# Closing sums of the last chunk: GpSimd halves block 2 as well, and the last columns go through the tower's first layer as 112 and 16

## The diff under test

In the last chunk block 2 is closed as block 3 is: after its last add for block 2, and ahead of its adds for block 3, GpSimd adds sums 2 and 3 onto 0 and 1, and VectorE adds those to its own two sums and the two to each other. The ReLUs wait for the new counts. `h1`'s products over z1 are split at column 112 (`HEAD`), the samples of the first seven chunks, in place of 124; they come before the column sums of the last chunk's blocks 0 to 2, and the last chunk's 16 columns are copied and multiplied together after block 3. `KEEP_WARM` goes from (4, 2, 1) to (3, 1, 1).

```diff
-HEAD = BC - GATHERS
+HEAD = BC - ROWS
-KEEP_WARM = (4, 2, 1)
+KEEP_WARM = (3, 1, 1)
+LAST_OF_BLOCK = [max(j for j, banks in enumerate(ADDS[LAST]) if BANKS_LAST[banks[0]][2] == k) for k in range(BLOCKS)]
@@ gpsimd
+            def halve_last(k):
+                wait_added(ADDS_BEFORE[LAST] + LAST_OF_BLOCK[k])
+                s = sum_scaled(LAST, k)
+                nc.gpsimd.tensor_tensor(s[:, 0:2], s[:, 0:2], s[:, 2:4], ALU.add).then_inc(last_halved, 1)
                 for j in range(len(ADDS[c])):
                     add(c, j)
+                    if c == LAST and j in LAST_OF_BLOCK[2:]:
+                        halve_last(LAST_OF_BLOCK.index(j))
-            pool.wait_ge(pool_added, ADDED[ADDS_BEFORE[-1] - 1])
-            last = sum_scaled(LAST, BLOCKS - 1)
-            nc.gpsimd.tensor_tensor(last[:, 0:2], last[:, 0:2], last[:, 2:4], ALU.add).then_inc(last_halved, 1)
@@ scalar
-            def keep_last_z1(part, rows):
-                act.wait_ge(z1_turned, 2 + part)
-                nc.scalar.activation(zsum[:, 1, LAST * ROWS + rows.start:LAST * ROWS + rows.stop],
-                                     misc[:, P + rows.start:P + rows.stop], ACT.Copy).then_inc(z1_summed, 1)
+            def keep_last_z1():
+                act.wait_ge(z1_turned, 3)
+                nc.scalar.activation(zsum[:, 1, HEAD:BC], misc[:, P:P + ROWS], ACT.Copy).then_inc(z1_summed, 1)
             def relu_last(k):
-                act.wait_ge(last_added, k + 1 + k // (BLOCKS - 1))
+                act.wait_ge(last_added, k + 1 if k < 2 else 2 * k)
@@ vector
-            def finish_last_block():
-                k = BLOCKS - 1
+            def finish_halved(k):
                 start, mine = sum_scaled(LAST, k), sum_dve(LAST, k)
-                dve.wait_ge(last_halved, 1)
-                dve.wait_ge(mac_done, MACS[LAST, BANKS1 - 1])
+                dve.wait_ge(last_halved, k - 1)
+                dve.wait_ge(mac_done, MACS[LAST, (k + 1) * GROUPS1 - 1])
                 nc.vector.tensor_tensor(mine, mine, start[:, 0:2], ALU.add).then_inc(last_added, 1)
-                dve.wait_ge(last_added, BLOCKS)
+                dve.wait_ge(last_added, 2 * k - 1)
                 nc.vector.tensor_tensor(c1[:, LAST % 2, k], mine[:, 0], mine[:, 1], ALU.add).then_inc(last_added, 1)
                     if c == LAST and i in LAST_FINISH:
-                        finish_last(LAST_FINISH.index(i))
+                        k = LAST_FINISH.index(i)
+                        if k < 2:
+                            finish_last(k)
+                        else:
+                            finish_halved(k)
-            finish_last_block()
+            finish_halved(3)
@@ tensor
             def turn_last_z1(part, blocks):
-                pe.wait_ge(z1_summed, 1 + part)
-            turn_last_z1(0, range(BLOCKS - 1))
-            pe.wait_ge(z1_summed, 2)
+            pe.wait_ge(z1_summed, 1)
             for o, ms in h1_tiles:
                 pe.matmul(o[:, 0:HEAD], wt1_sb[:, 1, ms], zsum[:, 1, 0:HEAD], start=False, stop=False)
+            turn_last_z1(0, range(BLOCKS - 1))
             ...
-            pe.wait_ge(z1_summed, 3)
+            pe.wait_ge(z1_summed, 2)
             for m, (o, ms) in enumerate(h1_tiles):
                 pe.matmul(o[:, HEAD:BC], wt1_sb[:, 1, ms], zsum[:, 1, HEAD:BC], start=False,
                           stop=m % 2 == 1).then_inc(h1_sum, 1)
```

More of the change, by code:

```diff
@@ L626, in _ @@
             relu_last(2)
-            keep_last_z1(0, range(0, ROWS - GATHERS))
             relu_last(3)
-            keep_last_z1(1, range(ROWS - GATHERS, ROWS))
+            keep_last_z1()
             act.wait_ge(h1_sum, H1 // P // 2)
@@ L725, in finish_last @@
             def finish_last(k):
-                end = max(j for j, banks in enumerate(ADDS[LAST]) if BANKS_LAST[banks[0]][2] == k)
-                dve.wait_ge(pool_added, ADDED[ADDS_BEFORE[LAST] + end])
+                dve.wait_ge(pool_added, ADDED[ADDS_BEFORE[LAST] + LAST_OF_BLOCK[k]])
                 dve.wait_ge(mac_done, MACS[LAST, (k + 1) * GROUPS1 - 1])
```

## What the kernel has to compute

```python
def _cin_forward(inputs, filters):          # inputs: (1024, 32 fields, 32 dims)
    x0 = prev = inputs
    outs = []
    for W in filters:                       # two layers of 128 filters
        z = jnp.einsum('bhd,bmd->bhmd', x0, prev)
        b, h, m, d = z.shape
        z = z.reshape(b, h * m, d)
        cur = jnp.einsum('bpd,pn->bnd', z, W[0])
        cur = jax.nn.relu(cur)
        prev = cur
        outs.append(cur)
    return jnp.sum(jnp.concatenate(outs, axis=1), axis=-1)

e = jnp.stack([tbl_0[ids[:, 0]], ..., tbl_31[ids[:, 31]]], axis=1)
z = _cin_forward(e, (filter_0, filter_1))             # (1024, 256)
h = jnp.concatenate([z, dense_ctx], axis=1)
h = jnp.maximum(h @ W_top1 + b_top1, 0.0)             # 512
h = jnp.maximum(h @ W_top2 + b_top2, 0.0)             # 256
y = h @ W_top3
```

## The kernel as it stood

| | |
|---|---|
| time, median of 3 runs | 244.97 us (243.93 to 247.37) |
| profiled execution's own time | 247.19 us |
| its span on the slowest core (core 5) | 245.1 us |
| spans of the 8 cores | 239.8 to 245.1 us |
| TensorE busy | 235.5 us (96%) |
| VectorE busy | 214.1 us (87%) |
| ScalarE busy | 206.0 us (84%) |
| GpSimd busy | 154.8 us (63%) |

### Its profile

The page is one execution under the profiler, slowest core; times in us unless marked ns, Lnnn a source line. Parts: engine busy times, 40 slices in busy tenths (PEclk is TensorE's granted clock), DMA queues, the critical chain, the costliest instruction groups (busy, mean ns, idle before and its releaser), DMA issues.

```text
span 245.1 us, 3880 instructions; the slowest of 8 cores (239.8 to 245.1 us)
## 1 busy us (share of the span) xinstructions
PE 235.5 (96%) x1031; PEld 189.8 (77%) x1031; DVE 214.1 (87%) x594; ACT 206.0 (84%) x690; POOL 154.8 (63%) x117
## 2 busy tenths in 40 slices
PE   7899799699999999999999999999999999999996
PEld 6686577578887888788878888788878887888785
DVE  0789999689996999889996999889997999789981
ACT  4589998399879997999888997999799999987921
POOL 4737666331798369863888189843845165988940
PEclk9999999699899988999899988999899999999999
DMA  4448879456627692839545891859393156770000
GB/s 126 98 121 236 206 143 259 107 139 195 88 48 136 107 280 45 164 79 275 97 88 110 199 213 21 163 107 268 56 172 61 29 84 116 185 184 0 3 0 0
DMA packets 18383, 30.70 MB, mean 125 GB/s; under 512 B 2553, under 2 KB 9210, under 8 KB 18362
## 3 DMA queue, kind: packets, MB, share of 16 engines
q0 software_dynamic: 7856, 15.21, 36.4%
q1 hardware_dynamic: 10362, 14.66, 19.1%
q10 hardware_dynamic: 144, 0.59, 0.9%
HBM read 14.86 MB, written 0.92 MB: 64 GB/s over the span
## 4 chain that ended last, share of the span: by engine, by line
PE 78%; DVE 16%; issue 3%; ACT 1%; POOL 1%; DVEq 0%; POOLq 0%
PE ring L944 21%; PE ring L936 21%; PE ring L935 21%; DVE acc_dve L709 4%; DVE eshift L709 3%; PE ring L984 3%; PE acc L906 3%; PE acc L907 3%; PE acc L912 2%; DVE prod L652 2%; DVE lo L658 1%; DVE x L678 1%; DVE f1l L800 1%; DVE c L732 1%; PE acc L917 1%
## 5 line engine op out<-in xcount | busy, mean ns | idle before, releaser
L709 DVE SCALAR_TENSOR_TENSOR acc_dve<-ring,ecol,acc_dve 128x128 f32<-128x128 f32 x392 | 107.4, 342 | 13.0 <-PE ring L944 8.1
L935 PE MATMUL ring<-f1l,c0h 128*128 128x512 f32 x256 | 103.6, 405 | 1.8 <-DVE f1l L800 1.8
L944 PE MATMUL ring<-f1h,c0l 128*128 128x512 f32 x256 | 102.9, 402 | 0.0
L936 PE MATMUL ring<-f1h,c0h 128*128 128x512 f32 x256 | 102.8, 402 | 0.0
L530 ACT ACTIVATE scaled_t<-ring,ecol 128x128 f32<-128x128 f32 x318 | 93.0, 411 | 10.7 <-PE ring L944 9.2
L935 PEld LDWEIGHTS ring<-f1l,c0h 128*128 128x128 f32 x256 | 49.7, 194 | 14.5 <-DVE f1l L800 2.0
L944 PEld LDWEIGHTS ring<-f1h,c0l 128*128 128x128 f32 x256 | 49.5, 193 | 11.6 <-DVE c0l L684 0.4
L936 PEld LDWEIGHTS ring<-f1h,c0h 128*128 128x128 f32 x256 | 49.6, 194 | 11.0
L396 POOL DMA_DIRECT2D acc_pool<-scaled_t x30 | 31.4, 1065 | 36.4 <-ACT scaled_t L530 36.1
L364 POOL DMA_INDIRECT emb<-in_table,table_row x32 | 36.7, 1146 | 8.1 <-issue 7.8
L530 ACT ACTIVATE acc_pool<-ring,ecol 128x128 f32<-128x128 f32 x112 | 38.3, 430 | 0.0
(11 more groups left out here) (122 smaller groups left out, 238.1 us busy)
## 6 DMA issues: line engine op xcount, KB each, us to landing
acc_pool<-scaled_t POOLq DMA_DIRECT2D x18, 512.0 KB, 5.3
eshift<-scratch SPq DMA_DIRECT2D x28, 256.0 KB, 5.8
acc_pool<-scaled_t POOLq DMA_DIRECT2D x12, 256.0 KB, 4.0
w_raw<-in_w SPq DMA_DIRECT2D x8, 256.0 KB, 3.3
e<-scratch SPq DMA_DIRECT2D x7, 256.0 KB, 4.9
acc_pool<-w_raw POOLq DMA_DIRECT2D x3, 512.0 KB, 4.8
scratch<-emb SPq DMA_DIRECT2D x14, 64.0 KB
e<-scratch SPq DMA_DIRECT2D x14, 64.0 KB, 4.9
```

What stands on the lines that cost most here:

```text
L709: nc.vector.scalar_tensor_tensor(out=acc, in0=t, scalar=e, in1=acc, op0=ALU.mult, op1=ALU.add).then_inc(mac_done, 1)
L935: pe.matmul(o, ch, f1l[:, h:h + HPB], start=True, stop=False)
L936: pe.matmul(o, ch, f1h[:, h:h + HPB], start=False, stop=False)
L944: pe.matmul(ring[:, (BANKS1 * c + i) % RING], c0l[:, c % 2, k * P:(k + 1) * P], f1h[:, h:h + HPB], start=False, stop=True).then_inc(filled, 1)
```

## Measured

New time over old: 1.0112, so slower.

The changed kernel takes 248.95 us (median of 22 runs, 246.22 to 253.76); the one before takes 245.53 us in the same comparisons (22 runs, 243.93 to 250.75). The ratio is 1.0112, 95% interval 1.0084 to 1.014: slower by about 1.1%, 2.75 us of 245.53 (245.53 x 0.0112). Some executions are in a slower state, with a lower granted clock on one die: medians are over all executions, ratios over the others alone (17 of these 22), and the profile of the kernel before is of a slow one, whose clock in the tail is 1.00 on all eight cores all the same. The profiled execution took 248.54 us, its span on the slowest core (core 1) is 246.7 us, and the eight spans are 243.6 to 246.7 us.

A forecast was written before the change was run, and what follows sets the result against it. The last chunk's tail, entered through VectorE, was taken to bound the end. Closing adds 0.3 us earlier plus 0.2 us behind the last column sums gave 0.5 us of 245: 244.4 us, range 243.2 to 245.8.

The forecast's parts named there:

- The adds of block 2: VectorE's tail chain: adds of 256 and 128 columns replace the 1.50 us reduction, about 0.77 us with gap, 0.73 less.
- The start of VectorE's closing: Block 2 in the tail: GpSimd's new halving (0.73 us) ends near 233.9, so VectorE starts some 0.25 us later than 233.68.
- GpSimd's own last halving: Block 3 in the tail: its end moves from 236.17 to about 237.0, later than the multiply-adds' end near 236.8.
- The last ReLU: End of VectorE's tail chain: block 3's closing adds, ahead of ReLU, start near 237.05 instead of 237.34, 0.3 us earlier.
- The 112 columns: TensorE ahead of the last column sums: these products run while VectorE is still adding, off the chain.
- one dummy matmul less and 16 columns in place of 4: TensorE behind the last column sums: last products start about 0.25 us earlier; 16 columns give perhaps 0.05 us back.
- The strongest slower way: GpSimd's backlog longer on some core: its second halving ends 1.5 us behind the multiply-adds, kernel about 246 us.

## Looking back

### Why the prediction was wrong

The forecast was 0.5 us faster, 244.4 us; the kernel takes 248.95, slower by 1.1%. **The main cause is that TensorE now stands idle for 1.62 to 1.74 us ahead of the last column sums, and its granted clock falls from 1.00 to 0.50 for the tail.** The stretch from the last ReLU to the last copy takes 6.67 to 8.00 us on the eight cores, against 5.15 before. Filling the idle time alone, with nine dummy matmuls in place of three, brought that stretch down to 5.05 us on all cores, and the kernel to a ratio of 1.0004 (0.9956 to 1.0052, from only five executions) and, in a second comparison, 1.0042 (0.9995 to 1.0089), against 1.0112 (1.0084 to 1.014) with three. The profile is no exception: over the executions that the ratios use, the mean granted clock of all cores is 0.985 for the changed kernel, 0.996 and 0.997 for the kernel before in two later sets of executions, and 0.996 with nine dummy matmuls in both.

Point by point:

- **The adds of block 2 were priced at 0.44 and 0.30 us; they took 0.93 and 1.24.** This is the step that failed first. The price came from the same shapes on block 3, where GpSimd stands idle; block 2's adds run while GpSimd makes block 3's sums, for which GpSimd needed 2.14 us. By the prediction's own times that GpSimd work runs beside the adds, and yet it kept the price of an idle neighbour. VectorE lost 0.6 us there where it should have gained 0.73. A single reduction over the same four sums at the same place, behind the same halving and beside the same GpSimd adds, took 1.05 us; the old reduction over six sums, which also ran beside those adds, took 1.50. The Trainium skill has a rule for this in "SBUF — State Buffer", "Who interferes with whom": a VectorE instruction with two inputs in SBUF contends with a GpSimd instruction that reads SBUF, and `tensor_reduce` never contends on this chip. Here the trace agrees: 0.93 and 1.24 us against 0.42 and 0.29 with GpSimd idle, and 1.05 us for the reduction beside GpSimd's adds. The eight multiply-adds, which take one input from PSUM, kept their pace: 2.15 us before and after.
- **The start of VectorE's closing, 0.25 us later for the new halving, was about right:** it starts 0.36 us behind the first dense product on the profiled core, 0.16 before. But GpSimd's own last halving, forecast to be the later input of the closing adds, ended 1.4 us ahead of the multiply-adds, because those came late.
- **The last ReLU, forecast 0.3 us earlier, comes 0.9 us later** (5.48 to 5.83 us behind the first dense product, 4.61 to 4.89 before). With the halving of block 2 alone, TensorE's order and dummy matmuls as before, it was as late (5.48 to 5.82); with TensorE's new order alone, block 2 closed by the reduction, it was not (4.52 to 4.92). So all of the 0.9 us is the adds'.
- **The 112 columns were called off the chain, and the dummy matmul in front was not weighed at all.** This step cost the most. The work that was taken out of that place had filled the wait: before, the products over 124 columns and four dummy matmuls stood behind block 2's ReLU and ended 0.19 to 0.27 us before the last ReLU released TensorE. Moved ahead, and with three dummy matmuls, they end early. With TensorE's part of the change alone the idle time was 0.68 to 1.08 us, and six of eight cores fell to 0.50; ratio 1.0058 (1.0011 to 1.0105). The late ReLU makes 1.62 to 1.74 us of it, and all eight cores fall. The Trainium skill, in "TensorE: Matmul & The Clock Gate", Part 1 on the HAM clock gate, has the same two levels of the clock and names the lower one as that of an idle array. This trace agrees in the levels and the direction, with 1.00 ahead of the stretch and 0.50 behind it.
- **Behind the last column sums, one dummy matmul less and 16 columns in place of 4 were to bring 0.2 us; they brought nothing.** Where the clock holds, the last products start 0.66 us after the column sums do, 0.77 before, as ScalarE's copy, which ends 0.6 us after the sums begin, now holds them in place of the second dummy matmul. From the products to `h2`'s first it takes 1.23 us, 1.12 before, so the 16 columns give the 0.11 us back and not 0.05. From the column sums to the last copy it is 4.70 us both times. The stretch from the last ReLU to the last copy is 0.09 us shorter all the same (5.06, 5.15 before), but ahead of the sums: they start 0.36 us after the ReLU does, 0.45 before. In the new order one wait of TensorE in front of these sums is gone; that this is the reason isn't shown, and the prediction didn't count on it.
- The strongest slower way was put as a longer GpSimd backlog, 246 us. GpSimd's last halving was not late, as it ended 1.4 us ahead of the multiply-adds; what GpSimd cost was VectorE's pace while it worked.

What stays open: the tail of the eight profiled cores grew by 2.1 to 4.1 us at the extremes (12.15 to 13.83 us from the first dense product to the last copy, 9.76 to 10.04 before), the kernel's time by 2.75 us. The time of the slowest core also depends on when its first dense product starts (227.95 to 233.52 us over the cores before, 228.19 to 231.93 after), and how the two meet in each execution wasn't followed. The split between the clock and the late ReLU is therefore the traces': about 2.6 us and 0.9 us on a typical core. With the halving of block 2 alone the kernel measured 1.0121 (1.0063 to 1.0178, four executions) and 1.0062 (1.0015 to 1.0109), where 0.9 us would be 1.0037: the first interval lies above that, the second holds it. One core of eight with a fallen clock in one of its two profiles, and a mean granted clock of 0.995 and 0.994 against 0.996 and 0.997 for the kernel before, make lost clock a likely reason for the rest, not a shown one for every run. Why the clock falls on one core and not on another behind much the same idle time stays open.

### What to carry to other kernels

Take the price of an instruction from rows in which its neighbours do what they will do after the change: a two-input VectorE add beside GpSimd's adds cost two to four times what it cost alone, and a one-input reduction over the same four sums took 1.05 us there, half of what the pair of adds took. Work that TensorE does while it waits isn't free to move: before moving or removing it, add up the idle time that is left ahead of the next release, and check the granted clock behind it. A tail of small matmuls pays for a lost clock: `h2`'s 16 products took 3.62 us in place of 1.95, with no other work to hide it behind.

### What the runs showed of the hardware that was not expected

- VectorE's two-input adds gave way to GpSimd's and not the other way round: GpSimd's pair took 2.14 us beside them, 2.16 before; VectorE's first add ended some 0.3 us after GpSimd's first of the pair, and its second at 234.08 us, 0.14 us after the pair did.
- The granted clock did not fall in the idle stretch but after it: on the profiled core TensorE was idle until 237.40 at a granted 1.00, and fell within the following 1.5 us (mean 0.79), while it was busy; it then ran at 0.50 for the whole of `h2`.
- Idle stretches of much the same length ended differently: with TensorE's new order alone, 0.68 us lost the clock on one core and 0.69 us kept it on another in the same execution, and 0.92 us kept it on a third.
